# Another order of the steps within a slot, on three engines of a gated delta-rule block

## The edit

The lists of steps of TensorE, ScalarE and VectorE are put in another order; the steps themselves, the semaphores and GpSimd's list stay. On ScalarE the root of finish moves ahead of the first silu, the silus follow each other, and beta_exp moves behind the load of the set with Exp and Ln. The middle of VectorE's list is left out here.

```diff
--- before.py
+++ after.py
@@ -1022,60 +1022,60 @@
                     project_next_keys(-1, t)
             for j in range(slots):
                 project_q_carry(j)
+                products(j, 0)
                 project(j, XQ)
+                level_x(j, 1)
+                read_state(j, 0)
+                grow(j, 1)
                 out_products(j, 0)
-                read_state(j, 0)
+                products(j, 1)
+                project(j, XV, range(0, 2))
+                solve(j, 0)
+                project(j, XV, range(2, 3))
+                project(j, XV, range(3, sh.kt))
+                products(j, 2)
                 out_products(j, 1)
-                products(j, 0)
-                level_x(j, 1)
-                project(j, XV, range(0, 2))
-                products(j, 1)
-                grow(j, 1)
-                project(j, XV, range(2, 3))
+                level_x(j, 2)
+                write_state(j, 0)
+                turn_k(j)
+                read_state(j, 1)
+                grow(j, 2)
+                products(j, 3)
                 out_products(j, 2)
-                solve(j, 0)
-                level_x(j, 2)
-                products(j, 2)
-                write_state(j, 0)
-                project(j, XV, range(3, sh.kt))
-                read_state(j, 1)
-                products(j, 3)
-                grow(j, 2)
                 solve(j, 1)
-                turn_k(j)
+                level_x(j, 3)
+                write_state(j, 1)
                 project_next_keys(j, 0)
-                write_state(j, 1)
-                level_x(j, 3)
-                products(j, 4)
                 grow(j, 3)
+                level_x(j, 4)
                 out_products(j, 3)
                 read_state(j, 2)
-                level_x(j, 4)
                 turn_v(j)
+                products(j, 4)
                 predict(j)
                 spread(j, "bc_a", 1, bc_a)
+                grow(j, 4)
                 out_products(j, 4)
-                grow(j, 4)
-                project_next_keys(j, 1)
-                out_products(j, 5)
-                level_x(j, 5)
-                project_next_keys(j, 2)
                 products(j, 5)
                 solve(j, 2)
+                level_x(j, 5)
+                project_next_keys(j, 1)
+                write_state(j, 2)
                 token_sums(j)
-                write_state(j, 2)
+                out_products(j, 5)
+                grow(j, 5)
                 read_state(j, 3)
+                spread(j, "bc_c", 0, bc_c)
+                products(j, 6)
+                project_next_keys(j, 2)
+                solve(j, 3)
                 out_products(j, 6)
-                spread(j, "bc_c", 0, bc_c)
                 gate_rows(j)
-                grow(j, 5)
-                products(j, 6)
-                solve(j, 3)
                 level_x(j, 6)
                 write_state(j, 3)
-                project_next_keys(j, 3)
                 turn_o(j)
                 grow(j, 6)
+                project_next_keys(j, 3)
 
         @block.scalar
         def _(act):
@@ -1325,47 +1325,47 @@
 
             for j in range(slots):
                 take_q_carry(j)
+                start_n(j)
                 take_raw(j, XQ)
+                take_x(j, 1)
                 take_raw(j, XK)
-                start_n(j)
-                take_x(j, 1)
+                finish_root(j)
                 hidden_silu(j)
-                take_n(j, 1)
                 take_w(j, 0)
-                finish_root(j)
                 take_raw(j, XV)
                 take_x(j, 2)
+                take_n(j, 1)
                 take_w(j, 1)
                 silu_of(j, XK)
+                take_n(j, 2)
                 silu_of(j, XQ)
-                take_n(j, 2)
-                beta_exp(j)
                 take_x(j, 3)
+                square_q(j)
                 take_k(j)
                 silu_of(j, XV)
                 exp_log_tables(j)
+                beta_exp(j)
+                take_v(j)
+                square_values(j)
+                take_x(j, 4)
                 take_n(j, 3)
-                take_v(j)
-                square_q(j)
-                take_x(j, 4)
-                square_values(j)
                 soft_abs(j)
+                soft_exp(j)
+                soft_relu(j)
+                take_x(j, 5)
                 take_n(j, 4)
-                soft_exp(j)
-                take_x(j, 5)
-                soft_relu(j)
-                normed(j)
                 take_w(j, 2)
                 soft_log(j)
+                normed(j)
                 square_predictions(j)
                 error_magnitudes(j)
                 decays(j)
-                take_w(j, 3)
                 take_n(j, 5)
                 square_errors(j)
+                take_w(j, 3)
                 gate_tanh(j)
+                take_x(j, 6)
                 square_roots(j)
-                take_x(j, 6)
                 o_squares(j)
                 take_n(j, 6)
 
@@ -1669,60 +1669,60 @@
                     dve.tensor_copy(M["half_bgh"][:, :], column(M["half_bg"], h + head_of("finish", j))).then_inc(Sm["fin_cols"], 1)
 
             for j in range(slots):
+                turn_n(j, 0)
                 head_columns(j)
-                turn_n(j, 0)
+                scale_up(j, 0)
+                pick(j, 0)
                 conv_tap(j, XQ, 0)
-                scale_up(j, 0)
+                pick(j, 1)
                 right_side(j, 0)
-                pick(j, 0)
+                finish_var(j)
+                turn_n(j, 1)
+                conv_tap(j, XK, 0)
+                conv_tap(j, XQ, 1)
+                finish_scale(j)
                 scale_up(j, 1)
-                turn_n(j, 1)
-                finish_var(j)
-                pick(j, 1)
-                conv_tap(j, XK, 0)
-                second_layer(j)
-                conv_tap(j, XQ, 1)
+                conv_tap(j, XK, 1)
+                conv_tap(j, XK, 2)
                 scale_up(j, 2)
                 new_state(j, 0)
-                finish_scale(j)
-                conv_tap(j, XK, 1)
                 pick(j, 2)
-                conv_tap(j, XK, 2)
                 conv_tap(j, XQ, 2)
+                second_layer(j)
                 right_side(j, 1)
+                turn_n(j, 2)
+                conv_tap(j, XV, 0)
+                conv_tap(j, XV, 1)
+                conv_tap(j, XV, 2)
+                pick(j, 3)
                 logits(j)
...
                 pick(j, 5)
-                new_state(j, 2)
-                take_sums(j)
+                turn_n(j, 5)
                 softplus(j)
                 right_side(j, 3)
                 scaled_keys(j)
-                turn_n(j, 5)
+                pick(j, 6)
+                take_sums(j)
                 decayed_keys(j)
                 scale_up(j, 6)
+                take_o(j)
+                new_state(j, 3)
+                gated(j)
+                features(j)
                 add_out(j)
-                pick(j, 6)
-                new_state(j, 3)
-                take_o(j)
-                features(j)
-                gated(j)
 
     clear(nc, Sm.values())
```

More of the change, by code:

```diff
@@ L1671, in _ @@
             for j in range(slots):
+                turn_n(j, 0)
                 head_columns(j)
-                turn_n(j, 0)
+                scale_up(j, 0)
+                pick(j, 0)
                 conv_tap(j, XQ, 0)
-                scale_up(j, 0)
+                pick(j, 1)
                 right_side(j, 0)
-                pick(j, 0)
-                scale_up(j, 1)
-                turn_n(j, 1)
-                finish_var(j)
-                pick(j, 1)
-                conv_tap(j, XK, 0)
-                second_layer(j)
-                conv_tap(j, XQ, 1)
+                finish_var(j)
[3 more added lines that the diff above has]
+                finish_scale(j)
+                scale_up(j, 1)
+                conv_tap(j, XK, 1)
+                conv_tap(j, XK, 2)
                 scale_up(j, 2)
                 new_state(j, 0)
-                finish_scale(j)
-                conv_tap(j, XK, 1)
                 pick(j, 2)
-                conv_tap(j, XK, 2)
                 conv_tap(j, XQ, 2)
+                second_layer(j)
                 right_side(j, 1)
+                turn_n(j, 2)
[3 more added lines that the diff above has]
+                pick(j, 3)
                 logits(j)
[L1694 to L1697, removed]
+                turn_n(j, 3)
+                new_state(j, 1)
                 scale_up(j, 3)
-                conv_tap(j, XV, 2)
-                new_state(j, 1)
-                turn_n(j, 3)
                 coefficients(j)
                 scale_up(j, 4)
+                decay_logits(j)
+                pick(j, 4)
+                turn_n(j, 4)
                 right_side(j, 2)
-                pick(j, 4)
-                decay_logits(j)
-                turn_n(j, 4)
+                soft_delta(j)
                 errors(j)
-                soft_delta(j)
```

(4 more changed lines are left out.)

## What the kernel has to compute

```python
q = short_conv(x @ Wq.T, conv_q); k = short_conv(x @ Wk.T, conv_k); v = short_conv(x @ Wv.T, conv_v)  # + silu
e = k @ Wsv.T - v                                    # per head
s = stack([sqrt(sum(e*e)), sum(abs(e)), 1 - cosine(v_hat, v)])
beta = sigmoid(_mlp(s, Wb1, bb1, Wb2, bb2)); amp = _mlp(s, Wa1, ba1, Wa2, ba2)
g = -exp(A_log) * softplus(k / norm(k) * amp + dt_bias)
def step(S, inp):
    q_t, k_t, v_t, g_t, b_t = inp
    S = S * exp(g_t)[..., None]
    delta = (v_t - einsum('bhk,bhkv->bhv', k_t, S)) * b_t[..., None]
    S = S + k_t[..., None] * delta[..., None, :]
    return S, einsum('bhk,bhkv->bhv', q_t * scale, S)
o = rms_norm(scan(step)) * norm_w * sigmoid(x @ Wg1.T @ Wg2.T + bg2)
return o @ Wo.T
```

## Where the time went without the edit

| | before |
|---|---|
| time, median of 3 | 2712.67 us (2711.14 to 2717.54) |
| profiled execution | 2721.78 us, span of its slowest core 2720.0 us |
| PE busy | 2179.5 us (80%) |
| DVE busy | 1728.6 us (64%) |
| ACT busy | 1705.0 us (63%), 5043 instructions |
| POOL busy | 965.5 us (35%) |
| mean granted TensorE clock, by core | 0.829 to 0.854 |

### One profiled run, no edit

One profiled execution on the slowest core, in us unless ns is written; L12 is line 12 of the kernel. 1 busy time (PEld: TensorE's weight loads), 2 busy tenths in 40 slices (PEclk: granted clock), 3 DMA queues, 4 the chain that ended last, 5 costly groups with the idle time before them and its releaser, 6 DMA issues. The chain is left out here.

```text
span 2720.0 us, 97858 instructions; the slowest of 8 cores (2699.4 to 2720.0 us)
## 1 busy us (share of the span) xinstructions
PE 2179.5 (80%) x39440; PEld 1403.2 (52%) x39440; DVE 1728.6 (64%) x4996; ACT 1705.0 (63%) x5043; POOL 965.5 (35%) x1671
## 2 busy tenths in 40 slices
PE   3868888878788888878788788888788787888788
PEld 2435555555555555555455555555455555555553
DVE  4746667676675667666566666666576666666633
ACT  1357676676766677676666767676676767676611
POOL 1024443344433443344234433444244433444300
PEclk9867788888887688887778888888888888887789
DMA  3000000000000000000000000000000000000100
GB/s 121 1 12 14 2 15 3 15 3 2 15 3 15 2 15 3 15 2 3 16 2 15 2 15 3 15 3 3 16 2 15 3 15 3 15 3 3 66 2 35
DMA packets 16305, 34.84 MB, mean 13 GB/s; under 512 B 2528, under 2 KB 5472, under 8 KB 15456
## 3 DMA queue, kind: packets, MB, share of 16 engines
q1 hardware_dynamic: 15552, 27.10, 3.1%
q10 hardware_dynamic: 288, 1.31, 0.1%
HBM read 26.05 MB, written 2.36 MB: 10 GB/s over the span
## 5 line engine op out<-in xcount | busy, mean ns | idle before, releaser
L1559 DVE TENSOR_TENSOR h_keys<-h_keys,h_decay_up 128x512 f32<-128x512 f32 x384 | 328.4, 855 | 233.1 <-PE h_ps_prods L875 232.2
L779 PE MATMUL h_ps_kv<-yT,wqkv 128*128 128x512 f32 x512 | 346.3, 792 | 28.0 <-ACT h_keys L1109 27.2
L875 PE MATMUL h_ps_prods<-h_keys 128*32 128x16 f32 (+1 forms) x11776 | 251.9, 198 | 127.4 <-issue 32.5
L875 PEld LDWEIGHTS h_ps_prods<-h_keys 128*32 128x32 f32 x11776 | 200.0, 119 | 287.0 <-issue 213.6
L792 PE MATMUL h_ps_kv<-yT,wqkv 128*128 128x512 f32 x520 | 328.6, 720 | 8.4 <-PEq L84 5.6
L702 POOL TENSOR_TENSOR h_del<-h_u,h_del 128x512 f32<-128x512 f32 x64 | 81.7, 1276 | 562.4 <-DVE h_del L1499 562.4
L665 POOL TENSOR_TENSOR h_sq_kk<-h_keys 128x512 f32<-128x512 f32 x64 | 74.6, 1166 | 498.9 <-ACT h_keys L1117 498.9
L1280 ACT COPY h_w<-h_ps_chain 128x128 f32<-128x128 f32 x256 | 68.1, 266 | 266.4 <-PE h_ps_chain L972 265.1
L960 PE MATMUL h_ps_chain<-h_S,h_keys 128*128 128x128 f32 x480 | 121.7, 338 | 99.3 <-DVE h_S L1602 74.7
L684 POOL TENSOR_TENSOR h_hid<-h_feat,w 128x256 f32<-128x256 f32 x192 | 132.5, 690 | 147.5 <-DVE h_feat L1439 133.4
L1393 DVE SCALAR_TENSOR_TENSOR h_v<-h_raw,h_convw,h_v 128x512 f32<-128x512 f32 x192 | 172.0, 896 | 3.6 <-ACT h_v L1109 3.4
(11 more groups left out here) (239 smaller groups left out, 5700.9 us busy)
## 6 DMA issues: line engine op xcount, KB each, us to landing
wqkv<-in_wq SPq DMA_DIRECT2D x17, 256.0 KB, 2.7
wqkv<-in_wk SPq DMA_DIRECT2D x17, 256.0 KB, 3.2
wqkv<-in_wv SPq DMA_DIRECT2D x17, 256.0 KB, 4.3
yT<-in_wo SPq DMA_DIRECT2D x1, 4096.0 KB, 15.2
f_x<-in_x SPq DMA_DIRECT2D x3, 1024.0 KB, 10.9
ffn_w<-in_ffn_w SPq DMA_DIRECT2D x1, 1024.0 KB, 7.1
bwT_kept<-bwT SPq DMA_DIRECT2D x1, 1024.0 KB, 3.9
x<-in_x SPq DMA_DIRECT2D x1, 1024.0 KB, 15.9
```

Source lines behind the costliest of these rows:

```text
L779: mm = pe.matmul(out[:, :], M["wqkv"][:, n % 2, x, t * P:(t + 1) * P], M["yT"][:, t, i * TT:(i + 1) * TT], start=(t == 0), stop=(t == sh.k ...
L875: mm = pe.matmul(out, M["k"][:, i % 4, u * P + rows.start:u * P + rows.stop], right[:, :, u * per + first:u * per + first + n, 1, :], star ...
L1559: dve.tensor_tensor(kk, kk, both_decays(dl, l), ALU.mult).then_inc(Sm["scaled"], 1)
```

## Expected

No engine was taken as full; TensorE, busy 80%, was nearest its limit, so the gain was read from its waits. Two thirds of 162 us, 108 us, off 2713 gave 2605 us, range 2500 to 2705 us.

## Measured

The edit saved 8.0% of the run time.

| | before | after |
|---|---|---|
| time, median | 2715.11 us | 2502.07 us |
| ratio, 95% interval | | 0.9202 (0.9162 to 0.9241) |
| span of the profiled core | 2720.0 us | 2496.7 us |
| PE busy | 2179.5 us | 2058.0 us |
| ACT busy | 1705.0 us | 1505.1 us |

The change won 8.0 points (one point is a hundredth of the time before, 27 us): 217 us by the ratio, where 108 us were forecast.

What follows compares the result with a forecast made beforehand.

Steps and rivals of the forecast that it cites:

- the table loads go: On ScalarE, the table loads at L1178 and nearly all at L1117 go: 182 us of its busy time.
- the loads are the mechanism: The diff adds and removes no arithmetic; what it removes is ScalarE's table loads, not worth their full 182 us.
- TensorE's five waits for ScalarE: TensorE's five longest waits that ScalarE ends: 50.4 + 30.0 + 28.4 + 27.2 + 26.2 = 162 us, the longest at L931.
- two thirds of them, 108 us, come back: Of TensorE's 162 us of waits, 108 us are won; the other third only changes which step releases it.
- The idle term: TensorE's waits that ScalarE ends, 162 us, counted as a gain of 108 us.
- products(0) fills the start of a slot: On TensorE at a slot's start, products(0) fills time formerly spent waiting for the inverse's last copy; no size of its own.
- take_n(6) behind the roots, and VectorE's longer runs of taps, could cost 82 us: Every slot could lose a table load's time, 82 us, giving 2795 us if nothing else is won; slower overall: 0.17.

Runs made afterwards that it cites:

- the slot's end mended: Kernel before with take_x(6) ahead of the square roots, token_sums and grow(5) between write_state(2) and read_state(3), products(0) first in the slot's projections: ratio 0.9598.

## Afterwards

### Why the prediction had the direction and missed the size

The main cause of the gain beyond the forecast, and of half of the 8.0 points, is TensorE's clock at the end of a slot. In the new order TensorE spends less time there at the lower of its clock's two levels: on core 5 that was 790 us of the span before and 564 after, and the same matmuls took 90 us less. Mending only this end in the kernel before won 4.0 points (0.9598 of the time before); on core 5 it took 101 us from TensorE's busy time and 21 us from its idle time. Putting ScalarE's square roots with their table load back ahead of the copy take_x(6), and nothing else, made the kernel after 158 us slower (ratio to the kernel before 0.9783 instead of 0.9202). With TensorE's steps around it put back as well the whole gain and more was gone (1.0142). The other half of the gain is idle time of TensorE, which the rest of the new order wins together with the missing loads.

- That the table loads go: right. 156 loads of 1283 ns went, and ScalarE's busy time fell from 1705.0 to 1505.1 us. The Trainium skill, ScalarE: Activation LUTs, section What ACT_TABLE_LOAD costs, gives about 1283 ns for the load itself; the trace agrees. The drain of about 1380 ns that the Trainium skill adds there does not show here: the 78 loads at L1117 had 1.4 us of idle time before them in all, and the next function starts 0.01 to 0.02 us behind a load.
- That the loads are the mechanism: only in part. Taken from the old order alone they were worth 0.8 points (22 us): two of TensorE's five waits for ScalarE nearly went, but VectorE then waited 102.3 us for beta_exp, and TensorE 25.9 us for the coefficients behind it, where it had waited 0.4. Two loads a slot put into the new order cost 4.4 points; VectorE's wait for beta_exp grew from 26.8 to 141.0 us, and TensorE's for the values from 6.9 to 49.7.
- That TensorE's waits for ScalarE, 162 us, are the most that it wins directly, and that two thirds of them, 108 us, come back: this step failed, as the sum had only idle time in it. The idle term came out. On core 5 the five waits fell from 155.5 to 43.7 us, 112 us, and all of TensorE's idle time fell by 112 us as well. That the second number equals the first is luck: the wait for VectorE's state, which the sum left out, fell from 77.2 to 3.7 us, one for its transposes rose from 1.5 to 82.9, and the rest cancelled. What the sum lacked is TensorE's busy time: it fell by 90 us on that core with the same matmuls, since less of it ran at the lower clock.
- The price of one wait shows the same. With the square roots put back ahead of take_x(6), the wait of grow(6) for take_x(6) grew from 3.8 to 105.1 us in all, and the kernel slowed by 158 us. Of 159 us on the slowest core 114 were busy time and 45 idle time: in one slot the granted clock was 0.59 for 12.5 us behind a wait of 1.62 us, where it had been 1.00.
- The Trainium skill, TensorE: Matmul & The Clock Gate, section HAM oscillation — how this bites in real kernels, tells of a kernel whose recurring waits for transfers throttle TensorE again and again, so that each next piece starts at the lower clock. The trace agrees: 0.50 over the last 12 us of a slot before, behind a wait of 1.73 us, and 117 stretches at the lower clock over the span of 64 slots. The kernel after still has 110, which are shorter on average.
- That products(0) fills the start of a slot: not shown by itself. In one slot of the kernel before, TensorE stood for 0.71 us there, until the last copy of the inverse was done. Putting products(0) back, together with the old order around write_state(2) and read_state(3), cost 3.6 points beyond the roots (1.0142 against 0.9783); the parts were not measured one by one.
- That take_n(6) behind the roots, and VectorE's longer runs of taps, could cost 82 us: the cost came, at another step, and was outweighed. TensorE waits 15.9 us for the copy take_n(6) after the change. It waits 82.9 us for transposes of the inverse; in 57 of these 64 waits, with 77.9 us, VectorE was at the convolution taps of the values, which the new list puts in one run of three. That the total equals the 82 us named is luck.
- What stays open: with the slot's end mended and the loads gone in the old lists the ratio was 0.9476. The last 2.7 points lie in the rest of the order, as idle time of TensorE; that they come from VectorE's shorter wait for beta_exp (104.0 us there, 26.8 us after) is argued, not shown.

### What to carry to other kernels

Price a recurring wait of TensorE by the wait and by the clock of the work behind it: read the granted clock in the stretches after the wait, compare the same matmuls at both levels, and put TensorE's busy time, and not only its idle time, into the sum. Put short copies that TensorE waits for ahead of ScalarE's table loads, and put independent products between two links of a chain through VectorE. Ask of an instruction to be removed which wait ends last behind it: two loads a slot fewer were worth 22 us in one order and 119 us in another. Try the lists of several engines together: here ScalarE's new list alone was 1.7% slower, and the two others alone 11.6%.

### What was not expected of the hardware

With ScalarE's square roots put back ahead of take_x(6), TensorE's granted clock in one slot was 1.00 up to a wait of 1.62 us and 0.59 over the 12.5 us behind it. TensorE had been busy for 8.02 of the 12 us before, that wait among them, and it was busy for 11.97 of the 12.5 us behind. The clock was back at 1.00 at the end of the slot's 128x512 projections of the values: the first four of these matmuls took 3.78 us, the next four 2.22 us. A mean of 0.59 between levels of 0.50 and 1.00 puts the lower one at about 10 of the 12.5 us, an estimate, six times as long as the wait.

VectorE's busy time rose by 113 us from before to after with the same 4996 instructions: the convolution taps of the keys took 915 instead of 742 ns each and those of the values 983 instead of 896. On core 5 the traces tie this to GpSimd. Of 192 taps of the keys, 4 met an instruction of GpSimd for over 50 ns before the change and 112 after it. These took 1040 and 1045 ns on average, the others 737 and 732. Of the taps of the values about as many met GpSimd (83 and 85), and these took 1302 ns instead of 1117. GpSimd's own busy time was about the same (965.5 and 983.9 us). No run parts this from other causes.
